# A layer kernel on one core: the image tile as a step of its own, or together with the last text tile

## The edit

The image tile is no step of its own any more. The first seven batches stay steps of four tiles; the eighth batch's tiles 0 to 2 are a step of three tiles (384 columns), and its tile 3 and the image tile, which lie side by side, are the last step of two tiles (256 columns). There are nine steps as before. Every step now goes through the same rounds; the special order of the last rounds, the special banks and homes of the image, and the VectorE version of one hidden pair are gone. Two of the six squares of the last step are GpSimd's, as in the other steps (the image's were all ScalarE's). The last batch is stored in two pieces, three tiles and one.

```diff
-        def mlp(b, pair=None, odd=0):
-
-            s = Step(b, pair, odd)
-            s.par = s.n % 2
-            s.before_two = s.before - 2 * QT
+
+        STEPS = [(b, 0, QT) for b in range(B - 1)] + [(B - 1, 0, 3), (B - 1, 3, 2)]
+
+        def mlp(n):
+
+            b, first, tiles = STEPS[n]
+            s = Step(b, b // 2, b % 2)
+            s.n, s.nt, s.nw, s.first = n, tiles, P * tiles, first
+            s.tile = s.before = b * QT + first
+            s.last = n == len(STEPS) - 1
+            s.par = n % 2
+            s.before_two = STEPS[n - 2][0] * QT + STEPS[n - 2][1] if n > 2 else 0
             return s
...
 
-            order = [mlp(b, b // 2, b % 2) for b in range(B)] + [mlp(None)]
-            steps = [None, None] + order + [None, None]
+            steps = [None, None] + [mlp(n) for n in range(len(STEPS))] + [None, None]
             for i in range(1, len(steps) - 1):
                 round_of(steps[i], steps[i - 1], steps[i + 1], steps[i - 2] if i > 1 else None)
...
-            for b in range(B):
+            for b in range(B - 1):
                 store_text(b, b * QT + QT)
-            sp.wait_ge(out_ready, B * QT + 1)
+            for n in (-2, -1):
+                first, tiles = STEPS[n][1], QT - 1 if n == -2 else 1
+                sp.wait_ge(out_ready, (B - 1) * QT + first + tiles)
+                sp.dma_start(out[B - 1, IMG + first * P:IMG + (first + tiles) * P, :].rearrange("(q p) c -> p q c", p=P),
+                             hid[:, bass.ds((B - 1) * QT + first, tiles), :]).then_inc(stored, 16)
+            sp.wait_ge(out_ready, TILES)
             for parity in range(2):
                 sp.dma_start(out.rearrange("(g a) t c -> a g t c", a=2)[parity, :, 0:IMG, :],
                              hid[64 * parity:64 * parity + 64, TILES - 1, :]).then_inc(stored, 16)
-            sp.wait_ge(stored, 16 * (B + 2))
+            sp.wait_ge(stored, 16 * (B + 3))
...
             def round_of(now, last, then, before):
                 if last:
                     powers3(last)
-                if now and now.image:
+                if before:
+                    finish(before)
+                if last:
                     add_b2(last)
-                elif last and last.image:
-                    finish(texts[-2])
-                    add_b2(last)
-                    finish(before)
+                if now:
+                    for g in POOL_SQUARES:
+                        square(now, g)
+                if then:
+                    powers2(then)
+                    add_x2(then)
+                if last and last.last:
                     finish(last)
-                else:
-                    if before:
-                        finish(before)
-                    if last:
-                        add_b2(last)
-                    if now:
-                        for g in POOL_SQUARES:
-                            square(now, g)
-                    if then:
-                        powers2(then)
-                        add_x2(then)
...
-            def last_rounds(before, text, image):
-                quantize_x(text)
-                scaled_out(before, 0)
-                turned(text)
-                gate(image, 0)
-                residual3(image, 0)
-                statistics3(image, 0)
-                scaled_out(before, 2)
-                scale_hidden(text, 0)
-                quantize_x(image)
-                scale_hidden(text, 1)
-                turned(image)
-                round_hidden(text, 0)
-                scale_hidden(text, 2)
-                round_hidden(text, 1)
-                round_hidden(text, 2)
-                hide_last(text)
-                for pair in range(G // 2):
-                    scale_hidden(image, pair)
-                for pair in range(G // 2):
-                    round_hidden(image, pair)
-                scaled_out(text)
-                scaled_out(image)
+                    V.tensor_tensor(y2[:, q:q + n], tile_pair(q // 2)[:, 0:n], twice(scale2[:])[:, 0:n], ALU.mult).then_inc(y2_ready, n)
 
             def round_of(now, last, then, before):
-                if now and now.image:
-                    last_rounds(before, last, now)
-                    return
-                if last and last.image:
-                    return
...
-                if last and not then.image:
+                if last:
                     scaled_out(last)
...
             def squares(s):
-                for g in range(G) if s.image else ACT_SQUARES:
+                for g in ACT_SQUARES:
...
             def round_of(now, last, then, before):
                 if now:
                     relus(now)
                     squares(now)
-                if now and now.image:
-                    gate(now, 0)
                 if last:
                     gelus(last)
                 for q in range(QT):
-                    if then and then.image and q == QT - 1:
-                        take_turned(then, mlp_z16[then.par], z2_turned, z16b_ready)
-                    if now and not now.image:
+                    if now and q < now.nt:
                         gate(now, q)
                     if last and q == 0:
                         hidden(last, 0)
...
                         high_half(then, halves2, z2_ready, z2_turned, hi2_ready)
                     if last and q == 2:
                         hidden(last, 2)
-                if then and not then.image:
+                if then:
                     take_turned(then, mlp_z16[then.par], z2_turned, z16b_ready)
...
-                if s.image:
+                for q in range(s.nt - s.last):
+                    cols = slice((s.first + q) * P, (s.first + q + 1) * P)
+                    dst = tile_pair(q // 2)[:, q % 2]
+                    pe.matmul(dst, rya[:, cols], wo_w[:, 0], start=True, stop=False)
+                    mm = pe.matmul(dst, ryb[:, cols], wo_w[:, 2 if s.half else 1], start=False, stop=True)
+                if s.last:
                     for a in range(2):
                         rows = slice(a * 64, a * 64 + 64)
-                        pe.matmul(tile_pair(0)[rows, 0], rya[:, rows], wo_w[:, 0], start=True, stop=False)
-                        mm = pe.matmul(tile_pair(0)[rows, 0], ryb_img, wo_w[:, 1 + a], start=False, stop=True)
-                else:
-                    for q in range(QT):
-                        cols = slice(q * P, (q + 1) * P)
-                        dst = tile_pair(q // 2)[:, q % 2]
-                        pe.matmul(dst, rya[:, cols], wo_w[:, 0], start=True, stop=False)
-                        mm = pe.matmul(dst, ryb[:, cols], wo_w[:, 2 if s.half else 1], start=False, stop=True)
+                        pe.matmul(tile_pair(0)[rows, 1], rya[:, rows], wo_w[:, 0], start=True, stop=False)
+                        mm = pe.matmul(tile_pair(0)[rows, 1], ryb_img, wo_w[:, 1 + a], start=False, stop=True)
                 mm.then_inc(attn_done, 1)
...
-            def down_last(s):
-
-                pe.wait_ge(gelu_ready, s.n * G + G)
-                pe.wait_ge(gated, B * QT + 1)
-                pe.wait_ge(hq_ready, s.n * (G // 2) + G // 2 - 1)
-                for part in (range(0, G - 2), range(G - 2, G)):
-                    if part[0]:
-                        pe.wait_ge(hq_last, 1)
-                    for q in range(QT):
-                        for g in part:
-                            mm = pe.matmul(last_tiles(q // 2)[:, q % 2], hq[:, g, q * P:(q + 1) * P], q2_w[:, g], start=g == 0, stop=g == G - 1)
-                        if part[0]:
-                            mm.then_inc(down_done, 1)
-
-            def down_image(s):
-                pe.wait_ge(hq_ready, s.n * (G // 2) + G // 2 - 1)
-                for g in range(G):
-                    mm = pe.matmul(down_tiles(s, 0)[:, 0], hq_img[:, g], q2_w[:, g], start=g == 0, stop=g == G - 1)
-                mm.then_inc(down_done, 1)
-
             def round_of(now, last, then, before):
-                if now and now.image:
-                    gated_out(now, last, range(1))
-                    for s, beside in ((last, now), (now, None)):
-                        turn_x(s)
-                        up(s, beside)
-                    down_last(last)
-                    down_image(now)
-                    return
-                if last and last.image:
-                    return
...
-                if now and then.image:
-                    gated_out(now, last, range(QT - 1))
+                if now:
+                    gated_out(now, last)
+                if then:
                     turn_z(then, last)
-                    gated_out(now, last, range(QT - 1, QT))
-                    squared_in(then)
-                else:
-                    if now:
-                        gated_out(now, last)
-                    if then:
-                        turn_z(then, last)
                 if last:
                     down(last, then)
```

(83 more changed lines are left out.)

1 line of the change is left out of this document (removed).

## The program it belongs to

```python
# attention block, second half (x: tokens x 192)
x = x + sr * y @ Wo_a.T
h = _ln(x, ln2_w, ln2_b)
kf = jnp.square(jax.nn.relu(h @ Wk_f.T))                    # 192 -> 768
x = x + jax.nn.sigmoid(h @ Wr_f.T) * (kf @ Wv_f.T)          # 768 -> 192
...
h = h + x                                                   # then layer norm again
# quantized feed-forward
xq = _quant_act(x0, alpha_a1)
x1 = jnp.einsum('bsd,hd->bsh', xq, wq1) * alpha_w1 * alpha_a1.mean() + b1
x1 = jnp.clip(jax.nn.gelu(x1, approximate=False), -10.0, 10.0)
hq = _quant_act(x1, alpha_a2)
x2 = jnp.einsum('bsh,dh->bsd', hq, wq2) * alpha_w2 * alpha_a2.mean() + b2
out = h + x2
```

## Where the time went without the edit

| what | value |
|---|---|
| median of 3 runs | 481.52 us (481.35 to 481.89) |
| the profiled execution: its own time, its span | 481.29 us, 479.5 us |
| TensorE busy | 410.6 us, 86% of the span |
| VectorE busy | 385.2 us, 80% |
| ScalarE busy | 255.3 us, 53% |
| GpSimd busy | 276.8 us, 58% |
| chain that ended last | TensorE 70%, VectorE 16%, ScalarE 7% |

### Its profile

One profiled execution on the slowest core, in us unless ns is written; L12 is line 12 of the kernel. 1 busy time (PEld: TensorE's weight loads), 2 busy tenths in 40 slices (PEclk: granted clock), 3 DMA queues, 4 the chain that ended last, 5 costly groups with the idle time before them and its releaser, 6 DMA issues.

```text
span 479.5 us, 6804 instructions
## 1 busy us (share of the span) xinstructions
PE 410.6 (86%) x2387; PEld 309.3 (64%) x2395; DVE 385.2 (80%) x807; ACT 255.3 (53%) x386; POOL 276.8 (58%) x280
## 2 busy tenths in 40 slices
PE   5899987769788887888856989999999999999954
PEld 5654443547676666666743858787787878695933
DVE  4779995999999999999938567869786979686594
ACT  1248775443534434435233458585857575758643
POOL 2133530899898889889540436464746474646162
PEclk9999999888988898889975999999999999999996
DMA  8800000000000000000032000000101010100011
GB/s 324 246 10 1 1 2 0 0 1 1 0 0 2 0 1 0 0 1 0 1 93 82 0 1 0 13 23 0 34 2 33 2 34 0 35 1 33 2 34 41
DMA packets 10489, 12.66 MB, mean 26 GB/s; under 512 B 600, under 2 KB 9176, under 8 KB 10456
## 3 DMA queue, kind: packets, MB, share of 16 engines
q1 hardware_dynamic: 9592, 9.77, 6.2%
q10 hardware_dynamic: 864, 2.47, 1.3%
HBM read 8.99 MB, written 3.24 MB: 26 GB/s over the span
## 4 chain that ended last, share of the span: by engine, by line
PE 70%; DVE 16%; ACT 7%; issue 4%; DMA 1%; POOL 1%; ACTq 0%; POOLq 0%; DVEq 0%
PE psum L1226 16%; PE psum L1372 14%; PE psum L1297 10%; PE psum L1288 5%; PE psum L1289 5%; PE psum L1413 3%; PE psum L1376 3%; PE psum L1405 2%; PE psum L1220 2%; PE psum L1326 2%; PE psum L1327 2%; PE psum L1404 2%; DVE arena L756 1%; ACT z L1090 1%; ACT z L1088 1%
## 5 line engine op out<-in xcount | busy, mean ns | idle before, releaser
L1372 PE MATMUL psum<-vf_w,arena 128*128 128x192 f32 x396 | 70.7, 328 | 0.5 <-ACT arena L1125 0.3
L1372 PEld LDWEIGHTS psum<-vf_w,arena 128*128 128x128 f32 x396 | 64.0, 190 | 2.1 <-issue 0.7
L1297 PE MATMUL psum<-arena,id 128*128 128x272 f32 (+1 forms) x240 | 59.2, 395 | 7.0 <-POOL arena L464 5.0
L1288 PE MATMUL psum<-k_all,id 128*128 128x272 f32 (+1 forms) x96 | 37.5, 479 | 27.5 <-DVE arena L756 23.7
L1297 PEld LDWEIGHTS psum<-arena,id 128*128 128x128 f32 x240 | 46.4, 194 | 16.1 <-DVE arena L750 7.7
L1120 ACT ACTIVATE arena<-psum,bias 128x512 f32<-128x512 f32 (+1 forms) x54 | 34.9, 651 | 30.9 <-PE psum L1226 30.9
L1288 PEld LDWEIGHTS psum<-k_all,id 128*128 128x128 f32 x96 | 21.8, 237 | 36.0 <-issue 31.6
L1138 ACT ACTIVATE arena<-psum,col,scale 128x512 f32<-128x512 f32 (+1 forms) x54 | 35.2, 746 | 6.7 <-PE psum L1405 6.6
L451 POOL TENSOR_TENSOR arena<-arena 128x1056 f32<-128x1056 f32 x12 | 23.4, 1948 | 24.0 <-DVE psum L714 24.0
L501 POOL TENSOR_SCALAR rs<-mv 128x4 f32<-128x4 f32 (+1 forms) x9 | 2.4, 267 | 58.8 <-DVE mv L833 58.8
L1289 PE MATMUL psum<-arena,z 128*128 128x272 f32 (+1 forms) x96 | 36.3, 467 | 0.0
(11 more groups left out here) (184 smaller groups left out, 1097.0 us busy)
## 6 DMA issues: line engine op xcount, KB each, us to landing
hid<-txt SPq DMA_DIRECT2D x8, 384.0 KB, 3.5
out<-hid SPq DMA_DIRECT2D x8, 384.0 KB
arena<-kf_src ACTq DMA_DIRECT2D x1, 768.0 KB, 6.9
arena<-w SPq DMA_DIRECT2D x1, 768.0 KB, 6.0
arena<-rows SPq DMA_DIRECT2D x1, 672.0 KB, 4.4
arena<-attn_w ACTq DMA_DIRECT2D x1, 576.0 KB, 4.5
vf_w<-vf_src ACTq DMA_DIRECT2D x1, 576.0 KB, 9.3
arena<-tok_w SPq DMA_DIRECT2D x1, 576.0 KB, 11.1
```

The costliest lines, as they stand in the source:

```text
L1288: pe.matmul(gain[par][:, cols], id32[:], slot(k_all, j)[:, at:at + n], start=True, stop=False)
L1297: mm = pe.matmul(gain[par][:, cols], id32[:], part, start=i == 0, stop=i == 2)
L1372: pe.matmul(ps[:, 0:C], kf[:, g, cols], vf_w[:, g], start=g == 0, stop=g == G - 1)
```

## Expected

Bound first by TensorE, then from 455.4 us by one dependent chain. The summed tail ended at 478.1 us against 475.67, 2.4 us lost (1.4 at high clock); taking 1.8 gave 483.3 us, range 481.5 to 485.5.

## On the chip

The kernel now needs 0.82% more time.

The changed kernel takes 485.53 us (median of 4 runs, 484.86 to 486.87) against 481.7 us before (median of 4, with the run made beside it); the ratio is 1.0082, with a 95% interval of 1.0058 to 1.0106. It is slower by 3.8 us.

A forecast was written before the change was run, and what follows sets the result against it.

The forecast's parts named there:

- What the old tail did side by side now stands in a row: Last rounds: only after the three-tile step's down projection (465.7 us) are two tiles quantized, turned and sent up (469.5).
- The terms up to the down projection of batch 6: Narrower last-batch squared matmuls gain 1.6 us less 0.35; third gate tile ends near 447.1 us, batch 6's down near 450.6.
- Up to about 430 us nothing changes: Everything before the tail: claimed unchanged up to about 430 us, the case being decided in the last 50 us.
- The first wrong term: After batch 6's down (450.6 us): 256-column pass, about 3.3 us, to 454.0; three-tile step's up projection ends near 457.0.
- The second wrong term: Last step, from up (469.5 us) to 474.2: six gelus, about 2.9 us for 256 columns, then scale, round and copy.
- the discount of 0.6 us: Tail's end: 2.4 us lost, or 1.4 if the clock stays high; 1.8 was taken.
- The sum itself: GpSimd's adds end at 478.1 us against 475.67 before, 2.4 us lost, with twelve down matmuls at low clock (2.0 us).
- The way to the other side: Smaller last step's hand-offs overlap more, three tiles are stored early, saving 3 us of tail: 480.3 us; chance of faster 0.12.

## Looking back

### Why the prediction was right in its direction and too small in its size

**The main cause.** The kernel is 3.8 us slower because the quantized branch of the last step was covered by that of the last batch and is now exposed. Leaving that branch out saves 10.3 us in the changed kernel and 1.5 us in the kernel before. Against these 8.8 us stands a gain of 5.3 us: with the branch left out in both, the changed kernel is the faster one, 475.23 against 480.49 us. Giving up the special order of the last rounds, with four tiles and the image tile kept as steps of their own, costs 8.3 us (490.22 us, against 481.97 for the kernel before beside it). The split into three and two tiles pays 4.7 us of that back by the medians and 3.4 us in the traces: the adds of the step ahead end 7.4 us sooner, while the exposed last step needs 4.0 us more (11.4 against 7.4 us from the adds of the step ahead to its own). Putting both quantized branches side by side again in the changed split took 484.29 us at best, so the order is not the whole of it: with two gate tiles in the last step, no order that was tried covers its branch as the kernel before covers the image's.

The prediction gave 483.3 us, 1.8 us slower, with a range to 485.5. The kernel took 485.53 us, just beyond that range, and the loss of 3.8 us is twice the one forecast. The mechanism was right and its size was not. Times of the trace after are given below less the 1.22 us by which that execution was late before the change acts.

**"What the old tail did side by side now stands in a row": right,** and this was named as the loss. The prediction had the last two tiles wait for the down projection of the three-tile step. In the trace a second path ends at the same time: the last gate tile ended at 462.6 us, and its tanh, gate, residual, statistics and GpSimd's norm factors took until 466.6, when VectorE was still scaling that step's sums (until 466.9). Here the omission costs nothing in the sum, but taking the down projection out of the way would not have let the last step start more than 0.3 us sooner.

**The terms up to the down projection of batch 6: right to 0.3 us, in part by luck.** The third gate tile was put at 447.1 us and that down projection's end at 450.6. In the trace they ended at 446.9 and 450.4 us. "Up to about 430 us nothing changes" was wrong: the round ahead had already gained 0.65 us, as the next step's attention matmuls cover three tiles. It was given back one round later, where the attention matmuls cover two tiles (1.7 us) instead of the image alone (0.9 us).

**The first wrong term: from batch 6's down projection to the end of the three-tile step's up projection, 450.6 to 457.0.** It was sized at 6.4 us and took 7.2 us (450.4 to 457.6), 0.8 more. The 256-column pass of the squared branch took 3.89 us and not 3.3. Half of the 6.64 us that thirty matmuls took at 512 columns would be 3.3, but the time doesn't go with the columns: 384 of them took 5.17 us, and the image's 128 in the kernel before 2.6 us. The pass goes through two PSUM banks, and TensorE's weight loads waited twice in it, 0.36 and 0.30 us, for ScalarE to empty one. Yet a faster pass would have gained nothing. It ended at 454.16 us, and at 454.20 VectorE had only just finished quantizing the three tiles. VectorE does that behind the scaling of batch 6's sums, which waits for batch 6's down projection, and that path took 3.8 us where 3.4 had been left. Six transposes, a copy and twelve matmuls behind it took another 3.4 us where 3.0 had been left. The lateness goes on: the down projection of three tiles ended at 466.5 instead of 465.7.

**The second wrong term: from the last step's up projection to its hidden values, 469.5 to 474.2.** It was sized at 4.7 us. The trace has 5.4 us (470.4 to 475.8), 0.7 more. The six gelus were sized well (2.84 us against 2.9), but for everything else 1.8 us was left, and it took 2.6: 0.5 us from the first up matmul to the first gelu, and 2.1 us from the last gelu to the end of the last hidden copy, in which VectorE was first still rounding an earlier pair and then a scaling, a rounding and a copy followed one another.

**The third: the discount of 0.6 us for a clock that might stay high.** The sum itself had 2.4 us. In the trace the last twelve down matmuls took 2.10 us, while eighteen of the same took 1.66 us in the round before. The granted clock was at half, 1.2 GHz, for all twelve. It had fallen about 0.6 us into the last step's up projection, whose 256-column matmuls went from 0.27 to 0.42 us each; before that, TensorE had been idle for 3.0 us, had transposed the last two tiles in 0.4 us, and had been idle again for 0.5 us. The clock did not rise again before the twelve were done. The term of the sum was right and the discount wrong for that execution; the changed kernel's other three executions have no trace. The Trainium skill, Perfetto Trace Analysis, "Matmul Optimizations", says that the engine scales its power with its use, so matmuls should be issued back to back; by that rule a chain with one engine at work at a time pays at the end. The trace agrees: the granted clock was 0.50 of full speed from 473 us on.

With the two terms and without the discount the sum is 2.4 + 0.8 + 0.7 = 3.9 us, next to the 3.8 us of the medians and the 4.1 us of the two traces. What is left in the latter is small: 0.2 us less up to batch 6's down projection, 0.4 us more over the remaining hand-offs, and a tail behind the last add that is 0.1 us shorter.

**The way to the other side did not come.** Hand-offs of a smaller last step did not overlap more, and nothing was gained from storing three tiles early: from the last add to the end of the span it was 3.8 us before and 3.7 us after.

**What stays open.** Whether any order makes the split of 3 and 2 as fast as the kernel before. With both quantized branches side by side in the same split a first version took 486.77 us and a second, which differs only in VectorE's order, 484.29 us. So an order of its own doesn't by itself bring back what was lost once there are two gate tiles in the last step; but these were two tries, and 2.5 us lay between them. The reordering was worth 2.5 us by the medians, where the wait that it removes was put at 1.1; in the aligned traces of the two versions the last add ends 1.6 us earlier. The difference isn't explained.

### What to carry to other kernels

At the end of a software pipeline nothing stands behind the last step, so its whole dependent chain is exposed unless it is drawn forward beside the step ahead. Making the last step wider, even when it makes the step ahead narrower and leaves the total alone, adds to that chain at every stage in it, here 3.9 us for a tile. Whether it pays depends on what the step ahead gains by it. In the same rounds, splits of the last five tiles into 4 and 1, 3 and 2, and 2 and 3 took 490.22, 485.53 and 492.17 us. To learn how much of a last stage is exposed, leave it out in both kernels and compare the times: that gave 10.3 us here against 1.5. When summing such a tail, go through it engine by engine: a term is as late as the slowest of its inputs, and each hand-off between VectorE, ScalarE and GpSimd is a term of its own.

### What the runs showed of the hardware

Executions of one kernel differ by more than the steps summed here: the four of the changed kernel have spans of 484.8, 483.5, 482.7 and 483.3 us with mean granted clocks of 0.934, 0.937, 0.944 and 0.937, the longest span at the lowest clock. Of the difference between the two traces, 1.08 us was there at 247 us and 1.22 us at 405 us, both in unchanged code, so that a difference in a trace should be taken from a point shortly before the change acts.

The clock at the end isn't the same from kernel to kernel for the same work. The last twelve down matmuls took 2.10 us after 3.27 us of idle time in the changed kernel, but 1.16 us after 2.60 us of it in the first side-by-side version:

```profile
476.95 1.16 PE L1409 MATMUL psum<-q_w,arena 128*128 128x192 bf16 x12 [2.60 <-ACT arena L1131]
```

Windows of 1 us over the last step show why the idle time just ahead of a burst is not enough to tell its clock. Each line has the window and its length, the busy time of TensorE's matmuls, its weight loads, VectorE, ScalarE and GpSimd, then the granted clock (1.00 is 2.4 GHz), the DMA share and GB/s. The changed kernel, in the up projection and in the idle time ahead of the down matmuls:

```profile
471.00:472.00 1.00, 0.48 (x6) 0.37 (x5) 0.42 (x1) 0.00 (x0) 0.00 (x0) 1.00 0.52 176
472.00:473.00 1.00, 1.00 (x8) 0.73 (x7) 0.00 (x0) 0.91 (x2) 0.00 (x0) 0.60 0.00 0
476.00:477.00 1.00, 0.00 (x0) 0.00 (x0) 0.37 (x1) 0.78 (x2) 0.00 (x0) 0.50 0.00 0
```

The first side-by-side version, in the last step's up projection, behind it, and ahead of the down matmuls:

```profile
470.00:471.00 1.00, 1.00 (x7) 0.61 (x5) 0.96 (x3) 1.00 (x3) 0.00 (x0) 0.50 0.00 0
472.00:473.00 1.00, 0.30 (x4) 0.30 (x5) 0.96 (x3) 1.00 (x3) 0.00 (x0) 1.00 0.00 0
476.00:477.00 1.00, 0.04 (x1) 0.05 (x2) 0.24 (x1) 0.63 (x1) 0.68 (x1) 1.00 0.00 0
```

In the first the clock had fallen to half before the idle time, in the second it had come back to full before it, and each level was kept through the idle time.
